# Top-64 threshold search: a smaller third step for rows whose first two counts lie on one side of the aim

**Profile.** How to read it: one execution, slowest core, us unless ns; L and a number is a source line. 1 busy time by engine, 2 the same in 40 slices (tenths; PEclk the granted TensorE clock), 3 DMA queues, 4 the chain that set the end, 5 groups by cost and what they waited for, 6 DMA issues and landing times. The chain is left out here.

```text
span 3737.6 us, 57123 instructions
## 1 busy us (share of the span) xinstructions
PE 3030.9 (81%) x15333; PEld 1254.9 (34%) x15554; DVE 2781.3 (74%) x6999; ACT 2424.2 (65%) x3507; POOL 1183.8 (32%) x3750
## 2 busy tenths in 40 slices
PE   6999799867777777777777777119999999999879
PEld 1577444332222222222222222003333333333354
DVE  3466555649999999999999999786666666666516
ACT  2466222249999999999999999105555555555420
POOL 0111000037777777777777777100000000000000
PEclk9799899969999999999999999559999999999889
DMA  0000100036000000000000000000000000000000
GB/s 20 7 1 0 51 1 0 0 86 206 22 1 1 0 0 0 0 0 0 0 0 0 0 0 1 0 24 11 20 10 19 10 19 10 19 10 10 13 19 12
DMA packets 25683, 56.59 MB, mean 15 GB/s; under 512 B 5800, under 2 KB 13528, under 8 KB 25416
## 3 DMA queue, kind: packets, MB, share of 16 engines
q1 hardware_dynamic: 25544, 55.12, 5.2%
HBM read 34.20 MB, written 14.02 MB: 13 GB/s over the span
## 5 line engine op out<-in xcount | busy, mean ns | idle before, releaser
L1782 DVE SCALAR_TENSOR_TENSOR b_em<-banks,b_e 128x512 f32<-128x512 f32 x1024 | 650.4, 683 | 331.9 <-ACT b_e L1713 195.4
L1270 DVE MAX8 f_cand<-banks 128x8 f32<-128x256 f32 x2048 | 761.4, 416 | 90.7 <-PE banks L1152 82.8
L1713 ACT ACTIVATE b_e<-banks 128x512 f32<-128x512 f32 x1024 | 536.8, 605 | 443.7 <-PE banks L1618 344.4
L1262 DVE TENSOR_SCALAR_CACHE_REDUCE f_s<-banks 128x2048 f32<-128x2048 f32 x256 | 580.9, 2269 | 16.9 <-PE banks L1152 16.9
L1152 PE MATMUL banks<-f_k,f_q 128*128 (+1 forms) x2003 | 555.7, 422 | 27.3 <-DMA f_k<-parts_k 14.3
L1169 PE MATMUL banks<-f_ones,f_reject 128*128 128x512 bf16 x1016 | 375.4, 387 | 205.5 <-DVE f_cand L1270 194.1
L1212 ACT ACTIVATE f_unused<-f_s,nt 128x2048 bf16<-128x2048 f32 x256 | 508.8, 1988 | 18.2 <-DVE f_s L1262 18.1
L1226 ACT ACTIVATE f_s<-f_s,nt 128x2048 bf16<-128x2048 f32 x256 | 508.9, 1988 | 3.6 <-POOL nt L1407 3.6
L1220 ACT ACTIVATE f_unused<-f_s,f_b1s 128x2048 bf16<-128x2048 f32 x256 | 508.9, 1988 | 3.2 <-POOL f_b1s L1389 3.2
L1641 PE MATMUL banks<-b_e,b_v 128*32 128x512 f32 x2048 | 490.6, 598 | 0.0
L1642 PE MATMUL banks<-b_em,b_v 128*32 128x512 f32 x2048 | 490.6, 598 | 0.0
(11 more groups left out here) (377 smaller groups left out, 4525.0 us busy)
## 6 DMA issues: line engine op xcount, KB each, us to landing
b_km<-stacks_k SPq DMA_DIRECT2D x16, 288.0 KB
b_q<-stacks_q SPq DMA_DIRECT2D x16, 288.0 KB
b_kt<-stacks_k SPq DMA_DIRECT2D x16, 288.0 KB
f_q<-parts_q SPq DMA_DIRECT2D x27, 128.0 KB
f_k<-parts_k SPq DMA_DIRECT2D x27, 128.0 KB
stacks_q<-f_q SPq DMA_DIRECT2D x3, 1152.0 KB
stacks_k<-f_k SPq DMA_DIRECT2D x3, 1152.0 KB
f_q<-f_q SPq DMA_DIRECT2D x3, 896.0 KB
```

The costliest lines, as they stand in the source:

```text
L1262: dve.tensor_scalar(s[t % RING][:], ps[:, 0:NB].rearrange("p a k -> p (a k)"), 1.0, None, ALU.mult, ALU.max, accum_out=mx_all[:, t:t + 1]) ...
L1270: dve.max(cand[t % 2][:, 8 * n:8 * n + 8], ps[:, NB + n // 2, (n % 2) * PART:(n % 2 + 1) * PART]).then_inc(near_read, 1)
L1713: act.activation(e[j % KEPT][:], ps[:, M_BANK[j % BATCH]], ACT.Exp).then_inc(exp_done, 1)
L1782: dve.scalar_tensor_tensor(out=em[j % KEPT][:], in0=ps[:, T_BANK[j % BATCH]], scalar=0.0, in1=e[j % KEPT][:], op0=ALU.is_ge, op1=ALU.mult) ...
```

**Starting point.**

| | us |
|---|---|
| median of 3 executions | 3736.61 (3735.43 to 3740.03) |
| profiled execution, its own time | 3739.32 |
| profiled execution, span | 3737.6 |
| VectorE busy | 2781.3 (74%) |
| ScalarE busy | 2424.2 (65%) |
| TensorE matmul busy | 3030.9 (81%) |
| GpSimd busy | 1183.8 (32%) |

**Computes.**

```python
attn = jnp.einsum('bhqd,bhkd->bhqk', q, k) / math.sqrt(DK)
dense = jnp.einsum('bhqk,bhkd->bhqd', jax.nn.softmax(attn, axis=-1), v)
_, idx = jax.lax.top_k(attn, TOPK)                 # TOPK = 64
keep = ...                                         # True at idx
attn_sp = jnp.where(keep, attn, jnp.float32(-1000000000.0))
sparse = jnp.einsum('bhqk,bhkd->bhqd', jax.nn.softmax(attn_sp, axis=-1), v)
out = gate * dense + (1.0 - gate) * sparse
```

**Change tried.**

`SLOPE` is halved. It stands twice in `step2`: once added, then subtracted again after the comparison, so a row whose counts lie on both sides of the aim (`cross` true) has it cancel; a row whose counts lie on one side moves by `-SLOPE * sd0 * over` alone. At this place `sd0` has been multiplied by `4 * AIM * STEP`.

```diff
 Z0, AIM, STEP = 1.91, 56.5, 0.78
-SLOPE = 1.0 / (16.0 * AIM * AIM)
+
+SLOPE = 0.5 / (16.0 * AIM * AIM)
 REJECT = 2.0 ** 60
```

**Outcome.** Run time went down by 2.5%.

The kernel after the change took 3645.61 us (median of 4, 3641.3 to 3646.16), the kernel before 3738.14 us (3735.43 to 3740.03). The ratio is 0.975 with a 95% interval of 0.9734 to 0.9767: faster by 92.5 us. That is two rounds of the loop over flagged tiles.

The account below looks back on a forecast made before the run. The prediction took the loop over flagged tiles, all on the path, to set the change: about seven tiles instead of three, 3736.6 + 4 x 46.1 = 3921 us, range 3780 to 4290 us.

Parts of the forecast that it names:

- The search doesn't move: Search on GpSimd, up to about 2360 us: same chain and shapes for every tile, so its time should not change.
- The price of a round and its place on the path: Loop ranking flagged tiles in full: 46.1 us per tile, nothing overlapping, all of it on the path.
- One or two lost: Loop over flagged tiles: one or two of the three old flags would go, set against the new ones.
- the rival to its forecast: Full steps overshoot in the three flagged rows; halving settles two, no new flags: 3644 us; chance of faster 0.09.
- Some three to twelve new flags: Third search step: halving leaves rows too far from the aim, flagging three to twelve more, in nearly as many tiles.
- a dozen or two: After the second count: estimated number of rows in 32768 some 8 to 12 off, more with too few.
- 0.9 of the right one: Third step's slope at the aim: full step lands on the aim, halved leaves about 0.55 of the rest.

**Why the prediction was wrong.**

**The cause.** The search aims at 56.5 scores above a row's threshold. A row whose third count is above 64 or below 49, or whose list of candidates isn't surely complete, flags its tile of 128 rows, and each flagged tile costs a round of 46.1 us in a loop with nothing beside it. Halving the third step of one-sided rows, those whose first two counts lie on one side of the aim, cut the flagged tiles from three to one; 2 x 46.1 = 92.2 us is what the medians show (92.5 us). The two tiles saved are 11 and 31: with the step halved in these alone, the kernel took 3642.33 us against 3736.99 us. With the full step and flags for counts above 64 only, the loop made two rounds and the kernel took 3690.0 us, so two of the three flags were for too many scores.

What is called the count from here on is a count outside the chip of all 32768 rows, by the kernel's formulas from the reference's inputs. It gives 8, 1, 3 and 10 flagged tiles for steps of 0, 0.5, 1 and 1.25 times the old one, as the chip does. By it, tiles 11 and 31 each held one row that the full step had carried from below the aim to a count above 64.

**The search doesn't move: right.** The forecast left the search as it was. It takes 1538 us before and 1539 us after, with the same work in it.

**The price of a round and its place on the path: right.** The forecast had 46.1 us a round, all of it on the path. With the step at zero the loop made eight rounds of 46.1 us, and from 1 to 10 rounds the time followed: 3645.6, 3690.0, 3738.1, 3966.7 and 4059.9 us for 1, 2, 3, 8 and 10.

**"One or two lost": right, at its upper end.** The forecast took one or two of the old flags to go. Two went, by the count both of them rows that the full step had carried too far. The prediction had this, with no new flags, only as the rival to its forecast, at 3644 us, and gave a faster kernel 0.09; the time came out there, at 3645.61 us.

**"Some three to twelve new flags": the step that failed.** The forecast was 3921 us (3780 to 4290), four flagged tiles more on balance, because the halved step was to leave rows too far from the aim. There were no new flags: one tile of three is left, and by the count its row, whose list isn't sure, was flagged before. Three things made the term too large.

- The number of rows far off after the second count. I supposed a dozen or two that were 8 to 12 off. With the step of one-sided rows at zero the loop made only 8 rounds (3966.67 us). The count has seven one-sided rows beyond the window, none as much as 12 off; the farthest had a count of 67, 10.5 off. A halved step settles all seven.
- Their side. I put more of them on the side of too few. By the count six of the seven had too many and one too few.
- What the length of a step does. I took the model's slope for 0.9 of the right one, so that half a step would leave 0.55 of the rest, with a scatter of 2. By the count the slope isn't too small: one-sided rows with 3 or more too few gained 4.6 scores on the mean by a full step where 4.0 were wanted, and those with 3 or more too many lost 4.2 where 4.2 were wanted. Half a step left 0.44 and 0.48 of the rest. Nor is the scatter the same for every length: in the rows with too few it was 1.5 after half a step and 2.2 after a full one. A longer step passes more scores, and in a few rows those lie crowded. The row of tile 31 was to gain 6.5 scores and gained 17 (50 to 67); half the step gained 7. Over all one-sided rows the spread of the third counts is nearly flat between half a step (1.19) and a full one (1.16), while zero (1.79) and 1.25 (1.38) are worse. So on the typical row halving costs next to nothing, and the flags are a matter of the farthest rows.

The trace of before had a hint: only three tiles in 256 flagged. A row may miss the window by falling short or by going too far, and three flags didn't say which. I gave the weight to a population I had reasoned out for rows that fall short; for the rows that were really flagged I had going too far only as a rival. The run with the step at 1.25 (4059.9 us, ten rounds) shows that too far was the side to look at.

**How far this reaches.** With the inputs drawn from five other seeds, the same count gives 2, 0, 3, 1 and 4 flagged tiles for the full step and 0, 0, 0, 0 and 1 for the halved one. That was counted, not run. It says that the halved step is never the worse one in these draws, and that the size of the gain is one to three rounds, or nothing, by the draw.

**What to carry to other kernels.**

Where a fallback loop's rounds come from the data, its time is rounds times price, and the number of rounds is the thing to find out: the price can be read from one trace, the number can't be argued from a bell curve's tails when it hangs on a few rows in 32768. Count it from the inputs by the kernel's own formulas, and find by which of the conditions each row is flagged, before changing a constant of the search. For a correction under noise, an error in the length has two sides: try a longer and a shorter one, since rows that went too far look like rows that fell short if one reads only the number of flags.

**What the runs showed of the hardware.**

Little was unexpected. VectorE's maximum over 128 x 2048 fp32 elements took 2295 ns at the median in every run, 2299 or 2300 ns where it read the PSUM banks, and the replacement 2275 ns with a load of 92 ns ahead of it. The Trainium skill, "VectorE: DVE Perf Modes", in the section on the trn2 errata, gives (N + 151) / 0.96 ns for an fp32 `tensor_tensor` addition, 2291 ns at 2048 elements. The trace of the kernel before agrees where it has such an operation, ahead of the search: a `tensor_tensor` subtraction over 128 x 2048 took 2291 ns (from 767.4 us). The maximum's 2295 ns are 4 ns from that. A second subtraction of the same shape (from 772.6 us) took 6040 ns; GpSimd was then working through a subtraction of that shape too (4.92 us, from 771.6 us). That the two held each other up is likely, and no run tests it.

The granted clock of TensorE was 0.50, the lower of its two levels (1.2 GHz), all through the loop, where it was busy 1.89 us in the 46.00 us of the one round, and 0.97 on the mean over what follows. The Trainium skill, "TensorE: Matmul & The Clock Gate", Part 1, names 1.2 GHz as the idle state; this trace agrees. What follows the loop took 1232.6 us after one round, 1234.6 us after three and 1235.0 us after eight, so no cost of the longer idle stretch shows beyond itself.
